# Attention takes its query tiles from the last to the first, and feed-forward and state-space preparation start with tiles 4 to 7

**Trace summary.** One profiled execution on the slowest core, in us unless ns is written; L12 is line 12 of the kernel. 1 busy time (PEld: TensorE's weight loads), 2 busy tenths in 40 slices (PEclk: granted clock), 3 DMA queues, 4 the chain that ended last, 5 costly groups with the idle time before them and its releaser, 6 DMA issues.

```text
span 1469.4 us, 38916 instructions
## 1 busy us (share of the span) xinstructions
PE 1241.4 (84%) x16312; PEld 744.8 (51%) x16328; DVE 1065.6 (73%) x1701; ACT 890.4 (61%) x1456; POOL 404.6 (28%) x277
## 2 busy tenths in 40 slices
PE   5787887898879999998857899888986999999894
PEld 3433332344457667766535333223454767677663
DVE  4668970435699999997556678625266999999947
ACT  3523457544579889995317244565346899889741
POOL 1499940124032322325100000002321222222321
PEclk9769998899889999999969789999997999999997
DMA  5000001200252232221010000000005332232200
GB/s 178 3 2 2 2 1 37 100 16 15 60 113 66 62 76 62 61 62 45 1 58 3 31 2 2 2 1 29 1 15 104 89 74 64 62 76 62 47 1 29
DMA packets 41197, 62.96 MB, mean 43 GB/s; under 512 B 17200, under 2 KB 30256, under 8 KB 40512
## 3 DMA queue, kind: packets, MB, share of 16 engines
q1 hardware_dynamic: 40736, 58.38, 16.4%
q10 hardware_dynamic: 288, 2.10, 0.3%
HBM read 19.68 MB, written 7.01 MB: 18 GB/s over the span
## 4 chain that ended last, share of the span: by engine, by line
PE 44%; DVE 23%; ACT 17%; issue 10%; DVEq 3%; POOL 1%; DMA 1%; ACTq 0%; SPq 0%; POOLq 0%
DVE region L1206 6%; PE PS L1620 5%; ACT L1028 4%; PE PS L1684 4%; PE PS L1732 4%; PE PS L1744 4%; DVE S L1402 3%; DVE region L1387 3%; PE PS L1860 3%; PE PS L1632 3%; PE PS L1908 3%; PE PS L1662 2%; PE PS L1914 2%; ACT region L1046 2%; DVE region L1390 2%
## 5 line engine op out<-in xcount | busy, mean ns | idle before, releaser
L790 POOL TENSOR_TENSOR region<-region 128x1024 f32<-128x1024 f32 x64 | 155.4, 2428 | 444.4 <-DVE region L1390 444.4
L890 ACT ACTIVATE region<-PS 128x512 f32<-128x512 f32 x288 | 164.5, 597 | 135.1 <-PE PS L1684 91.1
L1206 DVE TENSOR_REDUCE region<-PS 128x1 f32<-128x512 f32 (+3 forms) x304 | 180.0, 652 | 70.4 <-PE PS L1635 35.7
L1875 PE MATMUL PS<-region 64*64 64x64 f32 x4096 | 137.8, 222 | 0.0
L1875 PEld LDWEIGHTS PS<-region 64*64 64x64 f32 x4096 | 129.0, 135 | 11.1 <-issue 11.1
L1684 PE MATMUL PS<-region 99*128 99x512 bf16 x288 | 114.5, 420 | 23.3 <-ACT region L890 22.4
L1632 PE MATMUL PS<-region 96*128 96x512 bf16 (+3 forms) x384 | 116.0, 353 | 21.3 <-DVE region L1206 18.8
L745 POOL TENSOR_TENSOR coef<-var,power 128x4 f32<-128x4 f32 (+2 forms) x16 | 16.2, 1011 | 373.5 <-DVEq L1124 373.5
L1860 PE MATMUL PS<-ident,region 128*128 128x128 f32 x512 | 92.3, 307 | 20.7 <-POOL region L790 15.2
L1020 ACT COPY region<-PS 128x512 f32<-128x512 f32 x128 | 74.6, 583 | 55.3 <-PE PS L1860 54.7
L1395 DVE TENSOR_TENSOR region<-region 128x1024 f32<-128x1024 f32 x64 | 99.2, 1550 | 0.0
(11 more groups left out here) (246 smaller groups left out, 2644.9 us busy)
## 6 DMA issues: line engine op xcount, KB each, us to landing
region<-region SPq DMA_DIRECT2D x256, 128.0 KB, 2.3
region<-parts_scratch SPq DMA_DIRECT2D x72, 32.0 KB
X<-in_L_attn_x_dram SPq DMA_DIRECT2D x2, 1024.0 KB, 5.4
region<-in_L_ffn_factors_dram SPq DMA_DIRECT2D x2, 1024.0 KB, 6.7
out_dram<-X SPq DMA_DIRECT2D x4, 512.0 KB, 2.9
region<-parts_scratch SPq DMA_DIRECT2D x112, 16.0 KB
parts_scratch<-region SPq DMA_DIRECT2D x2, 768.0 KB, 3.3
w_in_s<-in_L_attn_W_in_dram SPq DMA_DIRECT2D x1, 1216.0 KB, 7.7
```

What stands on the lines that cost most here:

```text
L790: nc.gpsimd.tensor_tensor(PB1[:, r], PB1[:, r], PB2, ALU.add).then_inc(s_bb, 1)
L890: nc.scalar.activation(PB[:, u % (2 * G0), :], PS[:, 2 + u % 2, :], ACT.Exp).then_inc(s_p, 1)
L1206: nc.vector.reduce_max(MB[:, h:h + nh, k0 // 4], src, AX).then_inc(s_smu, 1)
L1875: last = mm(PS[q, 2 + half, (i % 4) * P + 64 * c:(i % 4) * P + 64 * c + 64], PB1[q, r, t], PC1[q, r, t], start=True, stop=True, tile_posit ...
```

**Timings so far.**

| | before |
|---|---|
| time, median of 3 runs | 1467.32 us (1465.64 to 1469.09) |
| profiled execution, its time and its span | 1471.16 us, 1469.4 us |
| TensorE matmul (PE) busy | 1241.4 us (84%) |
| VectorE (DVE) busy | 1065.6 us (73%) |
| ScalarE (ACT) busy | 890.4 us (61%) |
| GpSimd (POOL) busy | 404.6 us (28%) |
| chain that ended last | PE 44%, DVE 23%, ACT 17%, issue 10% |

**Task.**

```python
x = x + layernorm(attention(layernorm(x)))      # causal and local attention, 16 query heads, 4 key heads of 16
x = x + layernorm(feed_forward(layernorm(x)))   # ternary weights, 1024 hidden, relu squared, rms norm
x = x + layernorm(state_space(layernorm(x)))    # 64 heads, 64 states
x = x + layernorm(rank_mix(layernorm(x)))
# inside attention:
p_g = softmax(where(causal, scores, neg))       # query t sees keys 0..t
p_l = softmax(where(local, scores, neg))        # a window of 32 keys
out = 0.5 * (p_g @ v + p_l @ v) @ wo
```

**Modification.** The plan is computed anew. Position p of the plan is query tile 7 - p. The maxima of tile 7 and the first ten pieces of tile 6 stand ahead of the first score; after that the maxima run one tile (and up to ten pieces) ahead of the scores. The norms are now in halves: tiles 4 to 7 in a "norms" step within the last tiles' scores, and tiles 0 to 3 between the first squares of feed-forward. Feed-forward and state-space preparation take tiles 4 to 7 as their first half (HALVES, ORDER). In the first batch the turn-weight loads are issued behind the rows of the fourth position, no longer behind those of all eight, and the late steps are placed by the plan. Waits that were written for the old order are computed from the plan (`freed`). The arithmetic is the same. Cut to its core:

```diff
+ORDER = (4, 5, 6, 7, 0, 1, 2, 3)
+HALVES = (1, 0)
...
+    maxes = [[("max", p) + q for q in pieces(NT - 1 - p)] for p in range(NT)]
+    units = [[("score", p, j, g) for j in range(NT - p) for g in range(G0)] for p in range(NT)]
+    starts = [sum(len(u) for u in units[:p]) for p in range(NT + 1)]
+
+
+    ahead = [sum(len(m) for m in maxes[:p + 1]) + (min(10, len(maxes[p + 1])) if p + 1 < NT else 0) for p in range(NT)]
+    knots = [(0, -ahead[0])] + [(ahead[p], starts[p]) for p in range(NT - 1)]
+
+    def when(c):
+
+        for (c0, t0), (c1, t1) in zip(knots, knots[1:]):
+            if c <= c1:
+                return t0 + (t1 - t0) * (c - c0) / max(c1 - c0, 1)
+        return knots[-1][1]
+
+    plan, c = [], 0
+    for p in range(NT):
+        for step in maxes[p]:
+            plan.append((when(c), step))
+            c += 1
+        at_split = when(c)
+        plan.append((at_split, ("split", p)))
+        plan.append((min(at_split + 6, starts[p] - 0.5), ("rows", p)))
+        for n, step in enumerate(units[p]):
+            plan.append((starts[p] + n, step))
+        before = starts[p - 1] if p else -len(maxes[0])
+        span = (starts[p] if p else 0) - before
+        for n, part in enumerate((0.3, 0.5, 0.75)):
+            plan.append((before + part * span + 0.1, (f"local{n + 1}", p)))
+        after = starts[p + 1]
+        plan.append((after + 3.5, ("flush", p)))
+        span = max(len(units[p + 1]) if p + 1 < NT else 0, 4)
+        for n, part in enumerate((0.25, 0.5, 0.7)):
+            plan.append((after + 4 + part * (span - 4), (f"out{n + 1}", p)))
+    plan.append((starts[NT] + 0.5, ("last", NT - 1)))
+    plan.append((starts[NT - 2] + 4.2, ("norms", 0)))
+    for n in range(9):
+        plan.append((starts[NT - 2] + 1.3 * n + 0.4 if n < 5 else starts[NT - 1] + n - 3.4, ("late", n)))
+    return [step for _, step in sorted(plan, key=lambda x: x[0])]
+
+
+def done_before(plan):
+
+
+    table, counts = [], collections.Counter()
+    for step in plan:
+        table.append(dict(counts))
+        counts[step[0]] += 1
+    return table
...
+                    q = tile_at(i)
                     for j in range(3):
-                        sp.dma_start(QT[SPLIT + j:SPLIT + j + 1, :, i * P:(i + 1) * P],
+                        sp.dma_start(QT[SPLIT + j:SPLIT + j + 1, :, q * P:(q + 1) * P],
                                      MS[j * H0:(j + 1) * H0, :]).then_inc(s_mr, 16)
+                    if b == 0 and i == 3:
+                        loop_constants()
...
-                if b == 0:
-                    loop_constants()
 
...
-                root(b, "att_a", coef, 0, NT - 2)
-                root(b, "ff_a", rstd, 0, NT - 2)
-                root(b, "att_b", coef, NT - 2, NT)
-                root(b, "ff_b", rstd, NT - 2, NT)
+                root(b, "att_a", coef, 4, 8)
+                root(b, "ff_a", rstd, 4, 8)
+                root(b, "att_b", coef, 0, 4)
+                root(b, "ff_b", rstd, 0, 4)
...
-            def attention_norms(b, lo, hi, g):
-
-                moments(S, lo, hi, b * BLOCKS * NT)
+            def attention_moments(b, lo, hi):
+
+                dve.wait_ge(s_s, b * BLOCKS * NT + NT - lo)
+                moments(S, lo, hi)
                 variance(lo, hi)
+
+            def attention_added(b, lo, hi, g):
+
                 added(b, f"att_{g}", 0, lo, hi)
                 moments(X, lo, hi)
                 variance(lo, hi)
-                normalized(b, f"ff_{g}", X, lo, hi)
 
...
-                        if i == NT - 2:
-                            dve.wait_ge(s_xr, b * 16)
-                            attention_norms(b, 0, NT - 2, "a")
-                attention_norms(b, NT - 2, NT, "b")
+                    elif kind == "norms":
+                        attention_moments(b, 4, 8)
+                        dve.wait_ge(s_xr, b * 16)
+                        attention_added(b, 4, 8, "a")
+                        normalized(b, "ff_a", X, 4, 8)
                 for u in range(2 * HK):
+                    if u == 0:
+                        attention_moments(b, 0, 4)
+                    elif u == 2:
+                        attention_added(b, 0, 4, "b")
+                    elif u == 4:
+                        normalized(b, "ff_b", X, 0, 4)
...
-                pe.wait_ge(s_qt, b * NT + NT - 1)
+                pe.wait_ge(s_qt, (b + 1) * NT)
...
+                    q = tile_at(i)
+                    freed = lambda sem, kind, per=1: pe.wait_ge(sem, (b * NT + n_done.get(kind, 0)) * per)
...
-                        if half == 0 and k in (4, 6):
-                            transpose_input(b, 1, k, k + 2)
-                    transposed(b, 1)
+                        if half == 0 and k in (6, 7):
+                            transpose_input(b, 1, 2 * k - 8, 2 * k - 6)
```

More of the change, by code:

```diff
@@ L15 @@
+import collections
 from contextlib import ExitStack
@@ L146, in build @@
     plan = attention_plan(NT)
+    before = done_before(plan)
+    tile_at = lambda p: NT - 1 - p
     npieces = sum(s[0] == "max" for s in plan)
@@ L843, in late_constants @@
                     u = n - 1
+                    if n == 5:
+                        act.wait_ge(s_mr, NT * 48)
                     if n == 8:
@@ L890, in _ @@
                         nc.scalar.activation(PB[:, u % (2 * G0), :], PS[:, 2 + u % 2, :], ACT.Exp).then_inc(s_p, 1)
-                        if b == 0 and i == NT - 1 and late_slot(step) is not None:
-                            late_constants(late_slot(step))
                         u += 1
+                    elif kind == "late":
+                        if b == 0:
+                            late_constants(i)
                     elif kind == "local2":
@@ L936, in _ @@
                             act.wait_ge(s_qs, b * 2 + half)
[L937 to L940, removed]
+                            h = HALVES[half] * 512
+                            nc.scalar.activation(HQ[:, k - 1], hT[:, k - 1, h:h + 512], ACT.Square).then_inc(s_hq, 1)
+                        if half == 0 and k in (7, 8):
+                            transposed_input(b, 1, 2 * k - 10, 2 * k - 8)
                     if b == 0 and half == 1:
@@ L957, in copy_x @@
                     act.wait_ge(s_ix, b * NT + i + 1)
-                    nc.scalar.copy(XS[:, i, :], PS[:, X_BANKS[i], :]).then_inc(s_xc, 1)
+                    nc.scalar.copy(XS[:, ORDER[i], :], PS[:, X_BANKS[i], :]).then_inc(s_xc, 1)
                 def copy_bc(i):
+                    q = ORDER[i]
                     act.wait_ge(s_bdt, b * NT + i + 1)
-                    nc.scalar.copy(XV[:, :, i * P:(i + 1) * P],
+                    nc.scalar.copy(XV[:, :, q * P:(q + 1) * P],
                                    PS[:, 6 + i % 2, :].rearrange("p (k t) -> p k t", k=4)).then_inc(s_xv, 1)
                 for g in range(2):
-                    w = slice(4 * g, 4 * g + 4)
+                    w = slice(4 * HALVES[g], 4 * HALVES[g] + 4)
                     transposed_input(b, 2, 4 * g, 4 * g + 4)
@@ L1238, in _ @@
                     elif kind == "out1":
-                        if b == 0 and i == NT - 1:
+                        if b == 0 and i == NT - 3:
                             dve.wait_ge(s_w, 16 * NLOAD)
@@ L1265, in _ @@
                     dve.wait_ge(s_rl, b * 16 + u + 1)
-                    nc.vector.tensor_tensor(hT[:, u % HK, (u // HK) * 512:(u // HK + 1) * 512], RL[:, u % 2],
+                    h = HALVES[u // HK] * 512
+                    nc.vector.tensor_tensor(hT[:, u % HK, h:h + 512], RL[:, u % 2],
                                             RL[:, u % 2], ALU.mult).then_inc(s_hh, 1)
                 def step_inputs(g):
-                    w = slice(4 * g, 4 * g + 4)
+                    w = slice(4 * HALVES[g], 4 * HALVES[g] + 4)
                     dve.wait_ge(s_inc, b * NT + 4 * g + 4)
@@ L1362, in _, with weighted @@
                 nc.vector.memset(PS[:, 5, :], 0.0)
-                def weighted(lo, hi):
-                    dve.wait_ge(s_xc, b * NT + hi)
+                def weighted(lo, hi, copied):
+                    dve.wait_ge(s_xc, b * NT + copied)
                     return nc.vector.tensor_tensor(XW[:, lo:hi].rearrange("p t (h d) -> p (t h) d", d=HD),
@@ L1372, in _ @@
                 dve.wait_ge(s_tkc, b + 1)
-                weighted(0, 6)
+                weighted(4, 8, 4)
+                weighted(0, 2, 6)
                 def products(n, k):
@@ L1427, in slots @@
                         if first and k == 0:
[L1428 removed]
+                            weighted(2, 4, NT).then_inc(s_prep, 1)
                         else:
@@ L1496, in _ @@
                 gated_mean_square(4, 8)
-                moments(S, 4, 8, arrived)
+                moments(S, 4, 8, arrived + 4)
                 dve.wait_ge(s_rt, rooted(b, "gq_1"))
@@ L1552, in transpose_input @@
                     pe.wait_ge(s_xt, b * BLOCKS * NT + block * NT + max(i - 1, 0))
+                    q = ORDER[i] if block in (1, 2) else i
```

(61 more changed lines are left out.)

31 lines of the change are left out of this document (16 added, 15 removed).

**Estimate beforehand.** No engine alone was taken to bound the kernel: VectorE nearly full while maxima run beside scores, then TensorE and ScalarE taking turns. 1467 - 12 (new order) - 4 (turn weights) + 8 (norm chain) = 1459 us, range 1436 to 1482.

**After the run.** Slower: a run takes 4.2% more time than it did.

| | before, run beside it | after |
|---|---|---|
| time, median | 1468.2 us (1465.64 to 1473.49) | 1532.24 us (1530.09 to 1532.77) |
| ratio, 95% interval | | 1.0415 (1.0385 to 1.0446) |
| span of the profiled execution | 1469.4 us | 1530.9 us |
| PE, DVE, ACT, POOL busy | 1241.4, 1065.6, 890.4, 404.6 us | 1272.8, 1085.1, 890.1, 405.6 us |

What follows compares the result with a forecast made beforehand.

Steps and rivals of the forecast that it cites:

- The forecast of 8 us won: Whole kernel: 12 us gained by the new order, 4 by the turn weights, 8 lost to norms; 1467 to 1459 us.
- the new order's own balance of opening and maxima: Attention, per batch: 36 us of maxima hidden, less 19.5 in the opening and 10.5 on TensorE; 6 us gained.
- The norm chain: Norms of tiles 4 to 7 on VectorE between the short last tiles: 4 us lost per batch, 8 in all.
- the strongest way to the slower side: Short last tiles can't cover local, output and normalization steps; TensorE idles, clock falls: 12 us per batch, 1475 us; slower 0.31.
- The idle VectorE that I counted as time to be won: Last two tiles before, 60 score steps without maxima: VectorE busy 2.94 of 15 us; some 36 us of maxima fit there.
- the mixed stretch: Attention where maxima run beside scores: VectorE nearly full, busy 13.67 of 15 us before the change.
- The opening: Before the first score: 42 maximum pieces instead of twelve, 19.5 us added per batch with ScalarE idle.
- Maxima under the scores: Scores of tiles 7 and 6: some 56 maximum pieces, 36 us, slide under them per batch.
- 10.5 us of crowding on TensorE: Same scores: the maxima's matmuls take 20 us against 9.6 us spare on TensorE; about 10.5 us return as longer groups.
- The wait for turn weights: First batch: the 3.77 us wait on the chain goes, as loads are issued from the fourth tile on; 4 us gained.
- Feed-forward "gains about nothing": Feed-forward started directly behind the last attention output before, first 20 matmuls unbroken in 8.85 us; so about no gain.

**Why the prediction was wrong.**

I forecast 1459 us (1436 to 1482) and the kernel took 1532.24. The main cause: the new plan puts VectorE work that the old one ran where little or nothing waited for it to places where TensorE, and behind it ScalarE, wait at once. Two pieces of it make about 40 of the 61 us between the profiled spans. The norm chain of tiles 4 to 7, between the short last tiles, held tile 1 for 12.9 us in the second batch and 11.2 us in the first: 24 us, shown by moving it behind all other steps, after which tile 1's scores fell from 29.2 to 16.3 and from 30.6 to 19.4 us. And VectorE's small split and output steps ran beside GpSimd's ternary weights: 16.5 us, shown by leaving that arithmetic out, which gave 23.2 us back after the change but 6.7 us before it; that it acts through these VectorE steps is read from the traces. The forecast of 8 us won was 69.5 us off the 61.5 us lost between the spans: 16 us for the norm chain, 16.5 for GpSimd, 18 for the new order's own balance of opening and maxima, 4 for the turn weights, 6 for feed-forward, and 9 for parts that the forecast didn't have (a later first maximum in both batches, and 2.5 us behind the second batch's first half of feed-forward).

- **The norm chain, forecast at 4 us per batch: a mis-sized term.** I had named the short last tiles as the strongest way to the slower side and priced it at 12 us per batch, near what the chain cost; I took the wrong case as likely, and even that case gave 1475 us. Its reason was only half right: the local and output steps of the short tiles ran quickly without the chain. In the trace VectorE runs its instructions in the order of the plan, so an output step behind 9.4 us of norm work, with two root round trips of 1.0 us each on GpSimd, stood for all of it; TensorE waited 11.3 us for that one step, and the granted clock in the two 15 us stretches from there on was 0.69 and 0.62. Before, the same kind of chain lay in tile 7's scores, behind the output step of tile 6, where VectorE had no maxima left. It ran from 989.5 to 1002.8 us, the chain of waits from 979 to 1005 us passes through no VectorE instruction, and TensorE was busy (width, busy and instructions of PE, PEld, DVE, ACT, POOL; clock, DMA):

```profile
985.00:1000.00 15.00, 12.34 (x72) 3.29 (x72) 9.49 (x38) 10.64 (x21) 1.90 (x2) 1.00 0.01 2
```

  The idle VectorE that I counted as time to be won was the place where the chain cost nothing. Only part of the 24 us can be had back by these two moves: behind all else the chain cost 6.3 and 6.6 us ahead of feed-forward, and the time was 1517.73 us; with the chain cut in three in tile 2's scores it was 1521.79 us.
- **GpSimd: not in the forecast at all.** I read the mixed stretch in the second batch, where GpSimd does nothing, and carried it over to the first. There the split instructions, 175 ns alone, took 566 to 1568 ns on average, by their line, and tiles 7 to 5 took 22.3 us longer than in the second batch.
- **The opening, 30 more maxima ahead of the first score, forecast at 19.5 us more per batch: right.** Measured 20.9 us in the first batch and 21.0 in the second.
- **Maxima under the scores, forecast at 36 us won less 10.5 us of crowding on TensorE: the gain was too high.** In the second batch tiles 7 and 6 took 12.1 us longer with maxima among them, near the forecast (TensorE was busy 84.3 of the 90 us from the first score to the end of tile 5's). The other tiles, with the norm chain out of the way, took 31.4 us less, not 36. With the opening and 1.7 us more at the end the new order alone costs the second batch 3.4 us where I had forecast 6 us won. In the first batch 2.5 us are left for it by subtraction (30.2 less 11.2 and 16.5).
- **The wait for turn weights, 4 us to be won: misread.** The 3.77 us on the chain are ScalarE's drain behind a cast of 32 x 4096 elements of 3.60 us. No load was waited for: the next exponential starts 0.2 us behind the casts, and the cast stands there after the change, again at 3.60 us. Before (start, length):

```profile
245.33 3.60 ACT L835 CAST region<-region 32x4096 bf16<-32x4096 f32 x1
```

- **Feed-forward "gains about nothing": missed by 6 us.** Its first half takes 1.2 and 5.0 us longer. The norm chain there now covers four tiles and not two, so its normalization comes when GpSimd is already adding the hidden squares: the four instructions took 4.5 us in the second batch, against 0.7 us for two before. The next square on ScalarE then waited 3.5 us for VectorE, and the last transposes of the input 3.7 us for ScalarE's copies behind that square. This is read from the trace; no run tests it.

The normalization in the second batch's feed-forward, after (groups of 1066 to 1088 us):

```profile
L1162 DVE TENSOR_SCALAR S<-X,mv,rstd 128x256 f32<-128x256 f32 x4 | 4.5, 1182 | 0.0
```

and before (1004 to 1029 us):

```profile
L1145 DVE TENSOR_SCALAR S<-X,mv,rstd 128x256 f32<-128x256 f32 x2 | 0.7, 411 | 0.8 <-POOL rstd L745 0.8
```

My next theory, that the descending order itself is the cause, fell too: with the order turned back and the rest of the change kept, the kernel took 1565.74 us, and tile 6, which then held the norm chain and maxima together, 45.5 us in the second batch instead of 26.3. What stays open is how the old plan hid most of its own stretched split steps, and how those 19 us divide between the norm chain, of which 6.8 us are seen as one wait of TensorE, and the rest.

**What to carry to other kernels.**

An engine's idle stretch may already be in use as cover: before filling it, list the long in-order chains that run there today and say where each will stand, and what is queued behind it, after the change. Read a stretch in every repetition of the loop, since one in which another engine is busy has other instruction times. And open a wait on the chain down to its instructions before counting it as time to be won; a queue's name with a line may be a drain behind work that stays.

**What the runs showed of the hardware.**

VectorE instructions of 128 x 16 elements, 175 ns alone, took up to 2165 ns beside GpSimd tensor_tensor instructions of 1.9 to 2.4 us, and a normalization of 128 x 256 took 1182 ns on average beside GpSimd's sums (411 ns before); reductions from PSUM kept their length (666 against 653 ns). The Trainium skill, "SBUF — State Buffer", section "Who interferes with whom", says that a VectorE instruction with two SBUF inputs contends with a GpSimd instruction that reads SBUF, that tensor_scalar can enter a mode that contends too, that tensor_reduce never contends on trn2, and that the one that comes second waits for the whole of the first. Beside GpSimd's tensor_tensor the traces agree, down to the step from 178.17 us, which ends with GpSimd's; of reductions they show only those that read PSUM. Beside GpSimd's tensor_scalar instructions of 2.8 us they agree only in part, and there the measurement decides: VectorE's split steps lost at most 0.8 us there, and most kept their 175 ns while GpSimd, by its span in the profile, went on. The first split of the changed kernel shows it (start, length):

```profile
78.50 2.78 POOL L709 TENSOR_SCALAR region<-region 128x1024 f32<-128x1024 bf16 x1 [0.17 <-issue]
...
78.98 0.59 DVE L1245 TENSOR_TENSOR region<-region 128x16 f32<-128x16 f32 x1
...
79.90 0.18 DVE L1252 SCALAR_TENSOR_TENSOR region<-region 128x16 f32<-128x16 f32 x1
```

The 30 us of bare maxima (833 to 863 us) ran at a granted clock of 0.50, 1.2 GHz, although TensorE was busy 27.5 of 30 us by the profile, and two maxima took 1.19 us there. VectorE was busy 27.7 of the 30 us with them, so by these shares a faster TensorE would have won little; no run tests it.
